# Loads, constants and norms in one stage with a recurrent gate; a norm's scale and offset folded in early

### Which function is being tuned?

```python
x = L0_attn_latents                       # (8, 512, 128) float32
xn = _layernorm(x, axis=-1)
s = _L0_attn_ref(xn, ...)                 # own layernorm (gamma, beta), 16 heads of 64, softmax, Wo
g = _silu(_L0_ffn_ref(xn, ...))           # scan over the first axis: a recurrence of 8 steps
x = x + s * g
xn = _layernorm(x, axis=-1)
s = _L1_attn_ref(xn, ...)                 # ends: layernorm(out @ Wo, out_ln_g, out_ln_b)
g = _silu(_L1_ffn_ref(xn, ...))           # ternary weights: w + (clip(round(w / mean|w|), -1, 1) - w)
x = x + s * g
...                                       # two more layers, not touched

# _L0_ffn_ref, one step t of the scan over all tokens of batch entry t
ft = sigmoid(xt @ wf.T + c @ uf.T + bf); it = sigmoid(xt @ wi.T + c @ ui.T + bi)
gt = tanh(xt @ wc.T + c @ uc.T + bc)
c = ft * c + it * gt
# after the scan
h = tanh(x @ wo.T + c_final @ uo.T + bo)
```

### What does the change do?

The stages for the own load, the constants, n0 and norm_all are gone; their work is done in the stage of the recurrent gate, now front_stage. The tokens are ten units there: the eight entries, the core's own tokens, and these normalised again. Each is measured, normalised (half the blocks by VectorE, half by ScalarE) and turned a few steps ahead of the step of the recurrence that reads it. Tokens and the position weights load on SyncE's queue, the weights of the recurrence on ScalarE's. Gates rotate over five PSUM banks instead of six. ScalarE calls Sigmoid on one element (wake) after each group of square roots. The gate's output is one accumulated product instead of two with two adds; its silu runs at the start of the first attention, and so does the rounding of the ternary weights, one VectorE operation ahead of each of ten of its projection copies. For n2, GpSimd multiplies the gate g by the scale and adds g times the offset to x while the second attention runs, so that n2 only multiplies the normalised s by g and adds. TensorE has ten unread products there, and eight at the very start.

```diff
-        pairs = [(self.wt[n][:], w[f"L0_ffn_{n}T"]) for n in self.names]
+        pairs = [(self.wt[n][:], w[f"L0_ffn_{n}T"]) for n in self.names[:6]]
         pairs += [(self.bias[n][:], column(w[f"L0_ffn_{n}"])) for n in self.bias]
-        pairs += [(self.c_first[:], column(w["L0_ffn_in_c"])), (self.bo_row[:], row_bcast(w["L0_ffn_bo"], D))]
-        self.n_loads = len(pairs)
-        self.tokens_loaded = c.early.add("tokens", tokens)
+        pairs += [(self.c_first[:], column(w["L0_ffn_in_c"]))]
+        output = [(self.wt[n][:], w[f"L0_ffn_{n}T"]) for n in self.names[6:]]
+        output += [(self.bo_row[:], row_bcast(w["L0_ffn_bo"], D))]
+        self.n_loads, self.n_output = len(pairs), len(output)
+        self.came = [c.early.add(f"tokens{b}", [pair]) for b, pair in enumerate(tokens)]
+        self.came.append(c.early.add("own", [(c.x[:], w["L0_attn_latents"][0].rearrange("(q p) d -> p q d", p=P))]))
         self.loaded = c.early.add("recurrence", pairs)
+        self.output_loaded = c.early.add("gate_output", output)
...
-            if combine:
+            if combine and not folded:
                 @block.gpsimd
                 def _(pool):
-                    if affine_s is not None:
-                        pool.wait_ge(loaded, 16 * len(rows))
                     for g in range(GROUPS):
-                        s, gate = c.s[:, span(g), :], c.g[:, span(g), :]
-                        if affine_s is not None:
-                            wait_normed(pool, ("s", g))
-                            nc.gpsimd.tensor_tensor(s, s, over_blocks(rows[0][0][:], BLOCKS),
-                                                    ALU.mult).then_inc(gained, 1)
-                            pool.wait_ge(gained, g + 1)
-                            nc.gpsimd.tensor_tensor(s, s, over_blocks(rows[1][0][:], BLOCKS),
-                                                    ALU.add).then_inc(pool_done, 1)
-                        else:
-                            nc.gpsimd.tensor_tensor(gate, s, gate, ALU.mult).then_inc(pool_done, 1)
+                        gate = c.g[:, span(g), :]
+                        nc.gpsimd.tensor_tensor(gate, c.s[:, span(g), :], gate, ALU.mult).then_inc(pool_done, 1)
...
-                    dve.wait_ge(pool_done, g + 1)
-                    if affine_s is not None:
+                    if folded:
+                        wait_normed(dve, ("s", g))
                         chain.link(nc.vector.tensor_tensor(gate, s, gate, ALU.mult))
+                    else:
+                        dve.wait_ge(pool_done, g + 1)
...
+                if folded:
+                    for i in (place["s", 1], place["x", 0]):
+                        pe.wait_ge(var_ready, i + 1)
+                        unread_products(nc, c, c.ps[7], 5)
...
+GATES = 3
+GATE_BANKS = 5
+TURN_BANK = 5
+ROOTS = {0: (0, 1), 1: (1, 2), 2: (2, 3), 3: (3, 4), 4: (4, 5), "after_2": (5, 8), "after_5": (8, 9), "after_6": (9, 10)}
...
+                c.early.issue(sp, *[f"tokens{b}" for b in range(5)])
+                c.early.issue(sp, "position")
+                c.early.issue(sp, "tokens5", "tokens6", "tokens7", "own")
+                sp.dma_start(gain_col[:], column(gamma)).then_inc(rows_loaded, 16)
+                sp.dma_start(shift_col[:], column(beta)).then_inc(rows_loaded, 16)
+                c.early.issue(sp, "gate_output", "ternary")
                 for dst, src in ahead:
...
+                def turn(u):
+                    wait_normed(pe, u)
+                    if u >= 2:
+                        pe.wait_ge(copied, 1 if u == 2 else u)
+                    for q in range(QB):
+                        last = nc.tensor.transpose(turn_bank(u)[:, q * P:(q + 1) * P], target(u)[:, q, :], c.ident[:])
+                    last.then_inc(turned, 1)
...
-                    if t >= 2:
-                        pe.wait_ge(gated, 3 * (t - 1))
+                    pe.wait_ge(copied, t + 1)
                     for k, n in enumerate("fic"):
-                        nc.tensor.matmul(c.ps[3 * (t % 2) + k][:], wt["w" + n][:], allT[:, t, :], start=True,
+                        product = GATES * t + k
+                        if product >= GATE_BANKS:
+                            pe.wait_ge(gated, product - GATE_BANKS + 1)
+                        nc.tensor.matmul(c.ps[product % GATE_BANKS][:], wt["w" + n][:], allT[:, t, :], start=True,
                                          stop=False)
+                pe.wait_ge(narrowed, 1)
+                unread_products(nc, c, c.ps[7], 8)
+                turn(0)
+                turn(1)
+                pe.wait_ge(work.loaded, 16 * work.n_loads)
                 from_input(0)
                 for t in range(CORES):
                     pe.wait_ge(cready, t + 1)
                     for k, n in enumerate("fic"):
-                        nc.tensor.matmul(c.ps[3 * (t % 2) + k][:], wt["u" + n][:], cT[:, t % 2, :], start=False,
-                                         stop=True).then_inc(cpart, 1)
+                        nc.tensor.matmul(c.ps[(GATES * t + k) % GATE_BANKS][:], wt["u" + n][:], cT[:, t % 2, :],
+                                         start=False, stop=True).then_inc(cpart, 1)
+                    turn(t + 2)
+                    if t == 3:
+                        turn_hidden(0)
+                    if t == 4:
+                        second_hidden()
+                    if t == 5:
+                        pe.wait_ge(pos_added, 2)
+                        pe.wait_ge(summed, 2)
+                        nc.tensor.matmul(c.ps[7][:, 0:2], c.ones[:], row_sum[:], start=True, stop=True).then_inc(spread, 1)
+                    if t == 6:
+                        pe.wait_ge(scale_read, 1)
+                        turn_hidden(1)
                     if t + 1 < CORES:
                         from_input(t + 1)
-                    if t == 0:
-                        turn_hidden(0)
-                    if t == 1:
-                        pe.wait_ge(pos_opened, 1)
-                        pe.wait_ge(summed, 2)
-                        nc.tensor.matmul(c.ps[7][:, 0:2], c.ones[:], row_sum[:], start=True, stop=True).then_inc(spread, 1)
-                    if t == 2:
-                        pe.wait_ge(scale_read, 1)
-                        second_hidden()
-                    if t == 6:
-                        turn_hidden(1)
+                pe.wait_ge(work.output_loaded, 16 * work.n_output)
+                pe.wait_ge(copied, OWN + 1)
+                pe.wait_ge(gated, GATES * CORES - GATE_BANKS + 1)
                 pe.wait_ge(cready, CORES + 1)
                 for q in range(QB):
-                    last = nc.tensor.matmul(c.ps[3][:, q * P:(q + 1) * P], cT[:, CORES % 2, q * P:(q + 1) * P],
-                                            wt["uo"][:], start=True, stop=True)
-                last.then_inc(cu_ready, 1)
-                for b in range(NB):
-                    if b == 0:
-                        pe.wait_ge(gated, 3 * CORES)
-                    if b >= 4:
-                        pe.wait_ge(h_added, b - 3)
-                    for q in range(QB):
-                        last = nc.tensor.matmul(c.ps[b % 4][:, q * P:(q + 1) * P], c.xnT[:, b, q * P:(q + 1) * P],
-                                                wt["wo"][:], start=True, stop=True)
-                    last.then_inc(h_ready, 1)
+                    at = slice(q * P, (q + 1) * P)
+                    nc.tensor.matmul(h_bank[:, at], c.xnT[:, 0, at], wt["wo"][:], start=True, stop=False)
+                    last = nc.tensor.matmul(h_bank[:, at], cT[:, CORES % 2, at], wt["uo"][:], start=False, stop=True)
+                last.then_inc(h_ready, 1)
...
+                def root_of(group):
+                    first, after = ROOTS[group]
+                    act.wait_ge(var_ready, after)
+                    part = root[:, first:after].rearrange("p u q o -> p (u q o)")
+                    nc.scalar.activation(part, part, ACT.Sqrt).then_inc(root_ready, after - first)
...
+                def wake(function):
+                    act.wait_ge(filled, 3)
+                    nc.scalar.activation(awake[:], c.ones[:, 0:1], function).then_inc(woken, 1)
...
+                c.early.issue(act, "recurrence")
+                wake(ACT.Sqrt)
+                root_of(0)
+                root_of(1)
+                apply_to(0)
+                copy(0)
+                root_of(2)
+                apply_to(1)
+                root_of(3)
+                copy(1)
+                apply_to(2)
+                root_of(4)
+                act.wait_ge(woken, 1)
+                wake(ACT.Sigmoid)
                 act.wait_ge(position.loaded, 16 * position.n_loads)
-                root_of(0)
-                act.wait_ge(loaded, 16 * n_loads)
+                act.wait_ge(work.loaded, 16 * work.n_loads)
+                waked = 2
                 for t in range(CORES):
                     for k, n in enumerate("fic"):
```

(206 more changed lines are left out.)

227 lines of the change are left out of this document (112 added, 115 removed).

### What did one profiled run look like?

One profiled execution on the slowest core, in us unless ns is written; L12 is line 12 of the kernel. 1 busy time (PEld: TensorE's weight loads), 2 busy tenths in 40 slices (PEclk: granted clock), 3 DMA queues, 4 the chain that ended last, 5 costly groups with the idle time before them and its releaser, 6 DMA issues. The chain is left out here.

```text
span 841.3 us, 14000 instructions; the slowest of 8 cores (822.9 to 841.3 us)
## 1 busy us (share of the span) xinstructions
PE 700.8 (83%) x4441; PEld 425.0 (51%) x4441; DVE 527.2 (63%) x2127; ACT 364.1 (43%) x950; POOL 121.4 (14%) x248
## 2 busy tenths in 40 slices
PE   1499699999948899946979989899648999986996
PEld 0244345666634456633645656466225566653654
DVE  3858236666542777746868999979535677504543
ACT  2244336655533666622444444423134466634221
POOL 0020003434402233314200000000131000000000
PEclk9999799999978999985859999959859799976999
DMA  5240088500022400000532242420024200000000
GB/s 130 52 111 0 3 129 149 174 2 2 2 59 74 129 1 2 1 7 15 118 75 65 59 92 60 90 66 0 7 82 133 93 2 3 1 2 1 1 1 12
DMA packets 45432, 42.12 MB, mean 50 GB/s; under 512 B 15360, under 2 KB 36256, under 8 KB 45232
## 3 DMA queue, kind: packets, MB, share of 16 engines
q1 hardware_dynamic: 45360, 41.24, 21.1%
HBM read 39.45 MB, written 7.01 MB: 55 GB/s over the span
## 5 line engine op out<-in xcount | busy, mean ns | idle before, releaser
L903 POOL TENSOR_SCALAR a_probs<-a_probs,a_rinv 128x512 f32<-128x512 f32 (+3 forms) x128 | 76.6, 611 | 143.1 <-DVE a_rinv L1095 143.1
L1668 DVE TENSOR_TENSOR_SCAN d_results<-l_terms,l_bounds 128x81 f32<-128x81 f32 (+9 forms) x256 | 81.5, 319 | 5.0 <-ACT l_terms L2213 1.7
L1680 DVE TENSOR_TENSOR l_terms<-d_gram,d_results 128x6 f32<-128x6 f32 (+9 forms) x525 | 75.0, 196 | 0.1
L956 PEld LDWEIGHTS ps<-ident,a_probs 128*128 128x128 f32 x416 | 44.7, 140 | 43.2 <-POOL a_probs L903 38.0
L945 PE MATMUL ps<-a_KT,a_QT 64*128 64x512 f32 (+3 forms) x256 | 64.5, 561 | 1.9 <-ACT a_probs L1022 1.0
L1082 DVE TENSOR_REDUCE a_top<-ps 128x1 f32<-128x512 f32 x64 | 41.3, 686 | 36.9 <-PE ps L945 36.9
L956 PE MATMUL ps<-ident,a_probs 128*128 128x128 f32 x416 | 59.1, 280 | 5.8 <-ACT a_PT L1035 3.2
L1022 ACT ACTIVATE a_probs<-ps,a_top 128x512 f32<-128x512 f32 x64 | 43.4, 684 | 41.1 <-DVE a_top L1082 41.1
L969 PE MATMUL ps<-a_PT,a_V 128*64 128x128 f32 x832 | 59.2, 280 | 0.0
L2903 ACT ACTIVATE a_PT<-ps 128x512 f32<-128x512 f32 (+1 forms) x96 | 45.4, 528 | 31.8 <-PE ps L2743 20.1
L2011 PE MATMUL ps<-l_w,d_hT 128*128 128x128 f32 x256 | 50.8, 318 | 2.7 <-ACT d_hT L2151 1.4
(11 more groups left out here) (452 smaller groups left out, 1444.0 us busy)
## 6 DMA issues: line engine op xcount, KB each, us to landing
d_gram<-grams SPq DMA_DIRECT2D x28, 336.0 KB, 3.7
copies<-table SPq DMA_DIRECT2D x1, 5120.0 KB, 36.8
bias<-copies SPq DMA_DIRECT2D x4, 1024.0 KB, 12.5
l_w<-in_L_ffn_W_dram SPq DMA_DIRECT2D x16, 256.0 KB, 5.9
bias<-in_all_latents_dram SPq DMA_DIRECT2D x8, 256.0 KB, 5.5
l_keys<-key_rows SPq DMA_DIRECT2D x8, 256.0 KB, 5.2
l_wg<-in_L_ffn_wg_dram SPq DMA_DIRECT2D x8, 192.0 KB, 5.3
l_wu<-in_L_ffn_wu_dram SPq DMA_DIRECT2D x8, 192.0 KB, 5.4
```

The costliest lines, as they stand in the source:

```text
L903: nc.gpsimd.tensor_scalar(probs[:, n % PROBS, 0:width], probs[:, n % PROBS, 0:width], rinv[:, n:n + 1], 1.0, ALU.mult, ALU.mult).then_inc( ...
L956: last = nc.tensor.transpose(c.ps[T_BANK + side][:, k * P:(k + 1) * P], probs[:, n % PROBS, k * P:(k + 1) * P], c.ident[:])
L1668: return nc.vector.tensor_tensor_scan(line(results, p % (2 * PAIR)), line(terms, term_at(p)), line(bounds, bound_at(p)), 0.0, ALU.subtract ...
L1680: return nc.vector.tensor_tensor(to, coefs, both(p).unsqueeze(2).unsqueeze(3).broadcast_to([P, 2, n, 3]), ALU.mult)
```

### How long did it take before?

| what | before |
|---|---|
| time, median of 3 runs | 839.75 us (836.99 to 897.9) |
| profiled execution: its own time | 843.35 us |
| its span on the slowest core, core 7 | 841.3 us (cores 822.9 to 841.3) |
| granted TensorE clock, core 7 | 0.894 (cores 0.894 to 0.923) |
| PE, DVE, ACT, POOL busy share of the span | 83%, 63%, 43%, 14% |
| own load and constants | to 5.9 us |
| norm stage n0 | 6.6 to 16.0 us |
| norm_all | first token block measured at 19.44, last block copied out at 42.4 us |
| one block measured and normalised in norm_all (distance of two turns, 36.74 to 39.37 us) | 2.63 us |
| recurrent gate stage | 43.1 to 102.2 us |
| norm stage n2 | 370.3 to 385.5 us |

### What happened to the run time?

Change in run time: -3.3%.

The changed kernel takes 812.07 us (median of 4 runs, 808.54 to 820.12), the kernel before 838.68 us: a ratio of 0.9671 with a 95% interval of 0.9619 to 0.9723, 3.3% faster. The profiled execution took 813.38 us; its spans are 800.2 to 811.6 us on the eight cores, at a granted clock of 0.888 to 0.908. The ratio compares undisturbed executions: in the repeats on two other chips most executions of the kernels with the merged front, and some of the kernel before, were in a slower state, in which, as the profiled ones show, some cores run the first attention at a granted clock of 0.81 (116.3 instead of 98.8 us from its first to its last exponential), so that the changed kernel's median there was 836.29 and 831.09 us beside 840.34 and 840.54 us for the kernel before.

The account below looks back on a forecast made before the run. Up to the recurrent gate a serial chain, not an engine, bounds the kernel; in the loop TensorE is full. 32 - 9 - 4 + 5 + 5 = 29 us, less 2 for late loads: 812.5 us, range 803 to 823.

Parts of the forecast that it names:

- Start: Ahead of the recurrence: first recurrent product waits only for four measured, three normalised blocks, two turns, input products; 32 us earlier.
- Loop: Eight recurrence steps: each also turns a block, 8 x 1.11 = 9 us more, plus 4 us sticking out; 57 us instead of 44.
- what sticks out: In the loop: VectorE's other work and ScalarE's table reloads that TensorE's work does not cover, 4 us longer.
- Tail: Last state to first attention: silu moves into the attention, position table waits no longer, two adds become one; 5 us shorter.
- Rounding and silu in the first attention: First attention: rounding moves from the loop to its projections and should be free; silu with its table load moves there too.
- Norm of the third layer: GpSimd's two passes per half and VectorE's 5.6 us of waiting go; new passes fall into the second attention; 5 us less.
- strongest way to no gain: Loop at 8.5 us a step (11 us more), denser TensorE work costing clock in the attentions (16 us more): 839 us.

### Why the prediction came out right, and which terms were off

**Main cause.** The merged front. The changed kernel is 3.3% faster (ratio 0.9671, 0.9619 to 0.9723); with the fold of the norm's scale and offset alone the ratio was 0.9983 (0.9944 to 1.0022). With the merged front and without the fold the fastest of six executions took 816.3 us, 0.971 of the 840.34 us before on that chip; that is a single execution. In the traces (medians of the eight cores) the first projection of the first attention starts at 78.2 instead of 102.5 us, 24.3 us earlier; at the last operation 23.4 us are left. Of the front's gain at least half is overlap of the norms with the recurrence: on a second chip, with all eight blocks normalised ahead of the recurrence, in the same single stage with the same early loads, the projections started at 89.3 us instead of 75.3, 14.0 us later. That was still 12.8 us ahead of the old front at 102.1 us on that chip, by early loads, missing barriers and the norms of the core's own tokens, which no longer stand in front. The forecast of 812.5 us met 812.07, but that is luck in part: its sum had several terms that were off and cancelled, and two losses of 5.8 and 2.8 us that it did not have. The median core's span shortened by only 23.4 us where the time shortened by 26.6. (The terms also add up to 812.75, not 812.5.)

**Start: forecast 32 us earlier, measured 26.6.** The forecast was that the first product with the recurrent state waits for a few normed blocks, two turns and the input products. The mechanism held, the size did not. The sum priced the input products at full rate and let the loads land in time. On the changed kernel's slowest core the second turn was done at 14.4 us, but the last of the recurrence's loads, a vector of 0.5 KB, released the input products only at 16.47 us; six of the eight cores waited for it. Then they took 1.71 us a gate instead of 0.86, after TensorE had been busy for 1.72 of the 7 us from 9 to 16 us; the granted clock was 0.50, its level of 1.2 GHz, from 16 to 22 us. From the first of them to the first recurrent product it took 5.29 us. By these rows the wait cost 2.1 us and the low rate 2.7 us on that core. The low rate was nothing new: before the change that distance was the same (5.15 us, after 5.2, medians), so the forecast had counted on a gain there that did not come. With twelve more unread products in the gaps of TensorE the distance was 2.65 us, against 4.8 in the changed kernel on that chip. The Trainium skill, page TensorE: Matmul & The Clock Gate, section "What's actually happening", states that the throttled rate is the default and that activity releases it; that run agrees, with 2.65 against 4.8 us.

**Loop: forecast 13 us longer, measured 5.5.** The eight steps of the recurrence are bound by TensorE as forecast (39.92 of 40 us busy). But a turn, the four transposes that each step gained, was priced at 1.11 us, its duration in the old norm stage, where TensorE stood idle for 1.5 us ahead of each. In the full loop the same four transposes put 0.43 us between their start and the next product (24.74 to 25.17 us). In the run with all norms ahead, where such idle time also preceded each turn, that distance was 0.88 us (28.82 to 29.70) and the products behind took 1.71 us each: so the price was in the main that of the low rate, and the rest of the 1.11 us is time that overlaps with a product right behind. Eight turns at 0.43 are 3.4 us, not 9; with six of them moved out of the loop it was 2.3 us shorter. The other 2.1 us are what sticks out of ScalarE, in the last step, which on core 4 takes 7.79 us from state to state where it took 5.70: behind two table loads and the opening of the position table's hidden layer, its first gate starts at 67.89 us where the product had started at 64.06, and VectorE waits 3.53 us. Forecast for what sticks out was 4 us.

**Tail: forecast 5 us shorter, measured 3.2 from the last state to the first projection** (11.6 to 8.4 us), and 1.8 us more in the projections, which take 21.7 instead of 23.5 us up to the first score. That second part was not in the forecast: the first projections no longer run slowly. Before, on core 7, the granted clock was 0.50 from 98 to 103 us and 0.53 from 103 to 107 us; after, on core 4, 1.00 from 78 to 82 us.

**Rounding and silu in the first attention: forecast free, and free.** From its first to its last exponential that attention takes 98.8 us with and without them, and TensorE has no gap in the projections (18.00 of 18 us).

**Norm of the third layer, scale and offset folded in early: forecast 5 us, measured 5.3** from its first operation to the first product behind it (15.5 to 10.2 us, medians). It is the right mechanism: VectorE had waited 5.6 us there for GpSimd's two passes, and the wait is gone. The fold put in alone brought the same 10.2 us, and taken out of the changed kernel it cost 4.4 us there.

**Not forecast in the sum: the second attention, 5.8 us slower.** It takes 77.5 us at full clock, and 81.6 to 86.1 us where the granted clock falls near 0.5 early in its steps. The forecast's strongest way to no gain named lost clock in the attentions, at 16 us and from denser work of TensorE; the size was 5.8. In the trace of the kernel before one core of eight fell. With the fold alone, and the old front, six fell; with the merged front and without the fold, six; with both, eight, and seven or eight in the repeats; with both and TensorE kept busy ahead of the recurrence, six. So neither the fold's GpSimd passes nor the merged front is needed for it, and neither always brings it. Whether each makes it more likely is open, as is what decides it. In the run of the fold alone it took back the fold's gain: the two cores that kept the clock reached the first product behind the norm at 379.1 us, the other six at 383.8 to 387.8.

**The rest: 2.8 us lost** between that product and the last operation, in stages that were not changed. The forecast had nothing there, and no run shows the cause.

### What carries over to other kernels?

Price an operation that moves into a full stage by the distance that it takes among busy neighbours, not by its duration in a stage where its engine idles in between: here 0.43 against 1.11 us. Ask of a recurrence which block each step needs, and bring the rest behind its first step: that was worth at least 14 of the 26.8 us that the front gained on the second chip. When a forecast is met, hold each term against the trace all the same: three of these missed by 1.8 to 7.5 us, and a loss of 5.8 us stood in a stage whose slowing the sum had left out.

### What did the hardware show beyond that?

A load of 0.5 KB, issued last beside large ones, came late. DMA issues of the changed kernel, first 24 us, core 4 (KB each, us from issue to landing):

```profile
g_c_first<-in_L_ffn_in_c_dram ACTq DMA_DIRECT2D x1, 0.5 KB, 9.5
g_gain_col<-in_L_attn_ln_gamma_dram SPq DMA_DIRECT2D x1, 0.5 KB, 3.7
```

The first was issued at 6.95 us, behind nine other loads on its queue and while token blocks filled the DMA engines (0.96 busy, 232 GB/s from 3 to 9 us); the second, of the same size, at 17.11 us. Over the cores and chips the load of the first state took 5.0 to 12.2 us with the merged front, and 2.1 to 3.0 us in the kernel before. How much of that is the wait behind the other nine was not measured. The Trainium skill, page DMA: Bandwidth & Descriptors, section "Latency and other measured facts", says that the fixed cost of a transfer shrinks with lighter load on HBM; 9.5 against 3.7 us agree in direction.

The record of the granted clock and the rate of the products do not always go together. On core 0 of the changed kernel the window below says 1.00, and yet the input and first recurrent products were 5.3 us apart, as on core 4 where it says 0.50. The second window is from core 7 of the kernel before, whose products stood 1.84 and 1.71 us apart at a record of 1.00:

```profile
16.00:21.00 5.00, 5.00 (x7) 1.91 (x7) 2.79 (x15) 1.98 (x4) 0.00 (x0) 1.00 0.70 173
```

```profile
43.00:48.00 5.00, 4.88 (x6) 2.19 (x7) 4.27 (x18) 0.21 (x1) 4.76 (x13) 1.00 0.52 164
```

The Trainium skill, page TensorE: Matmul & The Clock Gate, section "Seeing it yourself", warns that the clock records of a profile can be unreliable; the distance between like products is the surer reading here.
